# A fusion layer's prologue: branch order, a product test for low parts, and moved weight preparation

**Trace summary.** How to read it: one execution, slowest core, us unless ns; L and a number is a source line. 1 busy time by engine, 2 the same in 40 slices (tenths; PEclk the granted TensorE clock), 3 DMA queues, 4 the chain that set the end, 5 groups by cost and what they waited for, 6 DMA issues and landing times.

```text
span 1575.6 us, 40362 instructions
## 1 busy us (share of the span) xinstructions
PE 1535.7 (97%) x12075; PEld 1506.2 (96%) x12075; DVE 1139.0 (72%) x3048; ACT 958.3 (61%) x2751; POOL 799.3 (51%) x1574
## 2 busy tenths in 40 slices
PE   7799999999999999999999999999999999999987
PEld 7799999999999999999999999999999999999986
DVE  4677777777767777777777767777777777767774
ACT  5566665666656666665666656666665666656553
POOL 2256455455455456454455455456454465455453
PEclk9999999999999999999999999999999999999999
DMA  6112102121111211102121111211102121111100
GB/s 178 44 51 51 43 22 59 50 59 45 43 33 41 62 50 49 40 24 59 50 59 46 41 36 41 62 50 49 39 25 60 50 59 46 38 39 43 30 19 16
DMA packets 44274, 74.78 MB, mean 47 GB/s; under 512 B 7091, under 2 KB 41207, under 8 KB 41631
## 3 DMA queue, kind: packets, MB, share of 16 engines
q1 hardware_dynamic: 44234, 74.28, 18.0%
HBM read 47.85 MB, written 17.89 MB: 42 GB/s over the span
## 4 chain that ended last, share of the span: by engine, by line
PE 85%; DVE 5%; ACT 5%; issue 3%; POOL 0%; DMA 0%; DVEq 0%; SPq 0%; ACTq 0%; POOLq 0%
PE attention L646 13%; PE attention L647 13%; PE attention L648 12%; PE feed_forward L824 11%; PE feed_forward L825 10%; PE transposing L651 8%; PE feed_forward L856 6%; PE feed_forward L859 6%; PE transposing L707 3%; ACT z_norm L1165 2%; ACT patches_T_hi L1118 1%; PE attention L802 1%; DVE y L1468 1%; DVE x_T L1422 1%; DVE feed_forward_parts L1550 1%
## 5 line engine op out<-in xcount | busy, mean ns | idle before, releaser
L560 POOL TENSOR_TENSOR hid_T_lo<-feed_forward_parts,hid_T_hi 128x256 fp32r<-128x256 f32 (+1 forms) x384 | 295.8, 778 | 96.2 <-ACT hid_T_hi L1118 91.4
L1550 DVE TENSOR_TENSOR feed_forward_parts<-feed_forward_parts,feed_forward 128x256 f32<-128x256 f32 (+1 forms) x378 | 162.5, 430 | 91.6 <-PE feed_forward L825 79.8
L824 PE MATMUL feed_forward<-z_T_hi,w_up_T_hi 128*128 128x256 f32 (+1 forms) x756 | 220.6, 310 | 0.0
L824 PE MATMUL feed_forward<-z_T_hi,w_gate_T_hi 128*128 128x256 f32 (+1 forms) x756 | 213.9, 301 | 0.0
L1541 DVE SCALAR_TENSOR_TENSOR feed_forward_parts<-feed_forward_parts,feed_forward 128x256 f32<-128x256 f32 (+1 forms) x378 | 163.6, 433 | 66.7 <-ACT feed_forward_parts L1204 63.0
L856 PE MATMUL feed_forward<-w_down_T_hi,hid_T_hi 128*128 128x256 f32 (+1 forms) x846 | 208.7, 287 | 1.7 <-POOL hid_T_lo L560 1.7
L859 PE MATMUL feed_forward<-w_down_T_hi,hid_T_lo 128*128 128x256 f32 (+1 forms) x846 | 205.6, 283 | 0.0
L500 POOL TENSOR_TENSOR minus_mean<-mean_var,minus_one 128x2 f32<-128x2 f32 (+1 forms) x128 | 24.9, 194 | 356.0 <-DVE mean_var L1503 324.3
L825 PE MATMUL feed_forward<-z_T_lo,w_up_T_hi 128*128 128x256 f32 (+1 forms) x756 | 203.7, 288 | 0.0
L825 PE MATMUL feed_forward<-z_T_lo,w_gate_T_hi 128*128 128x256 f32 (+1 forms) x756 | 203.6, 288 | 0.0
L1118 ACT ACTIVATE hid_T_hi<-feed_forward_parts 128x256 fp32r<-128x256 f32 (+1 forms) x384 | 164.5, 428 | 64.3 <-DVE feed_forward_parts L1550 64.3
(11 more groups left out here) (201 smaller groups left out, 4854.5 us busy)
## 6 DMA issues: line engine op xcount, KB each, us to landing
raw_pixels<-in_x SPq DMA_DIRECT2D x31, 1176.0 KB
out_h<-result SPq DMA_DIRECT2D x64, 256.0 KB, 2.1
x_rem_stacked<-x_split_rem_hi SPq DMA_DIRECT2D x128, 32.0 KB, 1.9
h<-in_txt SPq DMA_DIRECT2D x64, 60.0 KB, 1.8
x_rem_stacked<-x_split_rem_lo SPq DMA_DIRECT2D x64, 32.0 KB, 1.9
raw_pixels<-in_x SPq DMA_DIRECT2D x2, 588.0 KB
h_rem_next<-in_txt SPq DMA_DIRECT2D x64, 17.0 KB
result<-x_norm_rem_next SPq DMA_DIRECT2D x16, 68.0 KB
```

Of the source, the lines that this page charges most:

```text
L560: nc.gpsimd.tensor_tensor(hidT[1][:, c, 0:ff_cols], hid[HID(m_par, c)][:, 0:ff_cols], hidT[0][:, c, 0:ff_cols].bitcast(F32), ALU.subtract) ...
L824: nc.tensor.matmul(dst, weights[0], right[0], start=start, stop=False)
L1550: nc.vector.tensor_tensor(hid[HID(m_par, c)][:, 0:ff_cols], ga[c % 2][:, 0:ff_cols], (bank or fb[(2 * c + 1) % 3])[:, 0:ff_cols], ALU.mult ...
```

**Timings so far.**

| | us |
|---|---|
| median of three runs (1577.6 to 1579.92) | 1577.6 |
| the profiled execution | 1577.55 |
| its span | 1575.6 |
| TensorE busy | 1535.7 (97%) |
| VectorE busy | 1139.0 (72%) |
| ScalarE busy | 958.3 (61%) |
| GpSimd busy | 799.3 (51%) |

**Task.**

```python
h = tok(x)                                   # patches (768) @ W_embed + b_embed + pos_embed
h = concatenate([h, txt], axis=1)            # (64, 273, 256)
def attn(n):                                 # n = layernorm(h)
    q, k, v = n @ Wq.T, n @ Wk.T, n @ Wv.T
    y = softmax(q @ k.T) @ v + n
    return y / norm(y, axis=-1)
h = h + attn(layernorm(h))
def ffn(n):                                  # weights are int32 / 127
    return (silu(n @ w_gate.T) * (n @ w_up.T)) @ w_down.T
return h + ffn(layernorm(h))
```

**Modification.**

- The test is `general == 0`, so the usual pipeline's code stands ahead of the general one's.
- The largest low part is no longer searched by three reductions over 1536 columns. TensorE multiplies each weight's low part by itself (12 products of 128 columns, summed in a PSUM bank), and VectorE reduces the 128 x 128 result. The products take three numbers among the weight groups (14 instead of 11).
- The product of the query and key weights is issued behind the first tokens' transposes and the second image's first embedding.
- The gate weights' conversion to float is done by VectorE instead of ScalarE.
- The text of image 1 is loaded in the prologue instead of in the first slot.
- In the first slot VectorE adds the normalised attention behind the test's reductions, not ahead of the pixel fills.

```diff
@@ -77,8 +77,8 @@
     USE_H = 0
     USE_X = 1
     BEFORE = USE_X + DC
-    WQK, WV, GATE, UP, DOWN = 0, 1, 2, 5, 8
-    W_GROUPS = 11
+    WQK, WV, GATE, UP, DOWN, GRAM = 0, 1, (2, 3, 4), (5, 6, 8), (9, 11, 12), (7, 10, 13)
+    W_GROUPS = 14
 
     def offsets(before, uses):
         size = {kind: len(names) for kind, names in uses.items()}
...
@@ -388,6 +393,7 @@
             sp.dma_start(bias[:, :], b_embed.rearrange("(o d) -> o d", o=1).to_broadcast([P, dim])
                          ).then_inc(pos_loaded, 16)
             load_text(0, 0)
+            load_text(1, 1)
             load_rem(0)
             sp.dma_start(wstage[0][:, 2 * DC * dim:3 * DC * dim].rearrange("p (c d) -> p c d", c=DC),
                          wv.rearrange("(c p) d -> p c d", p=P)).then_inc(w_loaded[2], 16)
...
@@ -440,9 +446,8 @@
                     sp.dma_start(raw[:, :], x_rows[bass.ds((s.k + 1) * px_rows, px_rows), :]
                                  ).then_inc(px_loaded, 16)
                 stack_x_rem(s)
-                if s.ahead:
-                    if above_zero(T * s.n):
-                        after(h2_done, T * s.n)
+                if s.ahead and s.kind != FIRST:
+                    after(h2_done, T * s.n)
                     load_text(s.n + 1, s.m_par)
                 if s.j == 0:
                     copy_rem(s)
...
@@ -665,14 +670,24 @@
                     done = turn(bank[:, i * P:(i + 1) * P], src, P)
                 done.then_inc(w_turned, 1)
 
-            def transpose_ffn(g):
-                i = (g - GATE) // 3
+            def transpose_ffn(groups, third):
+                i = (GATE, UP, DOWN).index(groups)
                 pe.wait_ge(w_float, i + 1)
-                rows, across = (HC, DC) if g < DOWN else (DC, HC)
+                rows, across = (DC, HC) if groups == DOWN else (HC, DC)
                 blocks = [w_ffn[i][:, (q * across + c) * P:(q * across + c + 1) * P]
                           for c in range(across) for q in range(rows)]
-                at = 4 * ((g - GATE) % 3)
-                transpose_group(g, blocks[at:at + 4])
+                transpose_group(groups[third], blocks[4 * third:4 * third + 4])
+
+            def gram(i, w, groups):
+
+                pe.wait_ge(w_split, groups[-1] + 1)
+                bank = w_bank(GRAM[i])
+                lo = flat(w)[1]
+                chunks = W_STAGE // P
+                for c in range(chunks):
+                    part = lo[:, c * P:(c + 1) * P]
+                    done = nc.tensor.matmul(bank[:, 0:P], part, part, start=c == 0, stop=c == chunks - 1)
+                done.then_inc(w_turned, 1)
 
             def first_fill(j):
                 lo, hi = FILL[j % 3]
...
@@ -903,6 +918,10 @@
             pe.wait_ge(we_split, 1)
             for f in range(DC):
                 embed_one(0, f, ab[f])
+            pe.wait_ge(consts_set, 1)
+            pe.wait_ge(first_emb_out, DC)
+            transpose_embedding(0, None, USE_H, USE_H % 2)
+            embed_one(1, 0, EMB)
             pe.wait_ge(w_loaded[0], 16)
             pe.wait_ge(w_loaded[1], 16)
             st = wstage[0]
@@ -913,10 +932,6 @@
                                             st[:, (DC + e) * dim:(DC + e + 1) * dim],
                                             start=e == 0, stop=e == DC - 1)
             done.then_inc(w_turned, 1)
-            pe.wait_ge(consts_set, 1)
-            pe.wait_ge(first_emb_out, DC)
-            transpose_embedding(0, None, USE_H, USE_H % 2)
-            embed_one(1, 0, EMB)
             pe.wait_ge(w_loaded[2], 16)
             transpose_group(WV, [st[:, (2 * DC + e) * dim + c * P:(2 * DC + e) * dim + (c + 1) * P]
                                  for c in range(DC) for e in range(DC)])
@@ -925,12 +940,12 @@
             keep_warm(fb[2], 8)
             for f in range(DC):
                 transpose_x(0, 0, 0, 0, f, USE_X + f, (USE_X + f) % 2)
-            transpose_ffn(GATE)
+            transpose_ffn(GATE, 0)
             pe.wait_ge(w_split, WQK + 1)
             project(0, 0, 0, 0, USE_X + DC, None)
-            transpose_ffn(GATE + 1)
+            transpose_ffn(GATE, 1)
             project(0, 1, 0, 0, USE_X + DC, None)
-            transpose_ffn(GATE + 2)
+            transpose_ffn(GATE, 2)
             pe.wait_ge(emb_out, DC)
 
             def first_slot(s):
...
@@ -944,28 +959,31 @@
                 transpose_embedding(1, None, s.use("h"), s.bank("h"))
                 for key in range(T + 1):
                     transpose_probs(n, key, s.use(f"probs{key}"), s.bank(f"probs{key}"))
-                transpose_ffn(UP)
-                transpose_ffn(UP + 1)
+                transpose_ffn(UP, 0)
+                transpose_ffn(UP, 1)
+                gram(0, wgT, GATE)
                 for f in range(DC):
                     weigh(n, s.j, s.quad, f, s.use("probs2") + 1)
                 for f in range(DC):
                     transpose_x(n + 1, s.m_par, s.next_j, s.next_quad, f, s.use(f"x{f}"), s.bank(f"x{f}"))
-                transpose_ffn(UP + 2)
+                transpose_ffn(UP, 2)
                 for t in range(T):
                     attend(n, t)
                 fills(0)
                 fills(1)
                 project(n + 1, 0, s.next_j, s.next_quad, s.use("x1") + 1, None)
-                transpose_ffn(DOWN)
+                transpose_ffn(DOWN, 0)
                 project(n + 1, 1, s.next_j, s.next_quad, s.use("x1") + 1, (y_done, T * n + T))
+                gram(1, wuT, UP)
                 fills(2)
-                transpose_ffn(DOWN + 1)
+                transpose_ffn(DOWN, 1)
                 fills(3)
-                transpose_ffn(DOWN + 2)
+                transpose_ffn(DOWN, 2)
                 fills(4)
                 fills(5)
+                gram(2, wdT, DOWN)
                 embed(0, s.use("fill5") + 1)
-                pe.wait_ge(w_lo_seen, 4)
+                pe.wait_ge(w_lo_seen, 1)
                 turn(fb[0][0:1, 0:P], lo_any[:, 0:1], P).then_inc(w_lo_seen, 1)
 
             def odd_slot(s, general):
...
@@ -1104,12 +1122,12 @@
                 last_down(images - 1, general)
 
             first_slot(Slot(FIRST, 0, 0, 0))
-            pe.wait_ge(w_lo_seen, 7)
+            pe.wait_ge(w_lo_seen, 4)
             general = pe.value_load(lo_flag[0:1, 0:1], min_val=0, max_val=1)
-            with pe.If(general != 0):
+            with pe.If(general == 0):
+                pipeline(False)
+            with pe.Else():
                 pipeline(True)
-            with pe.Else():
-                pipeline(False)
 
         @block.scalar
...
@@ -1230,23 +1248,21 @@
             act.wait_ge(consts_set, 1)
             for f in range(DC):
                 first_out(0, f)
+            first_out(1, 0)
             weights_hi(WQK)
-            first_out(1, 0)
             weights_hi(WV)
             first_out(1, 1)
             normalise_x_rem(0, None)
-            act.wait_ge(w_loaded[4], 16)
-            nc.scalar.activation(w_ffn[0], w_ffn[0].bitcast(I32), ACT.Copy).then_inc(w_float, 1)
             for f in range(DC):
                 x_tokens_hi(f, 0, USE_X + f, (USE_X + f) % 2)
-            weights_hi(GATE)
+            weights_hi(GATE[0])
             projection_hi(0, 0)
-            weights_hi(GATE + 1)
+            weights_hi(GATE[1])
             projection_hi(0, 1)
             for t in range(T):
                 x_part(0, 0, t)
             x_rem_part(0)
-            weights_hi(GATE + 2)
+            weights_hi(GATE[2])
 
             def first_slot(s):
                 n = s.n
...
@@ -1579,10 +1595,10 @@
                 dve.wait_ge(first_loaded[half], 16)
                 nc.vector.tensor_copy(PIX_TO(half, cols_), PIX_FROM(half, cols_)).then_inc(first_moved[1], 1)
 
-            def largest_lo(i, w, splits):
-                dve.wait_ge(w_split, splits)
-                nc.vector.tensor_reduce(lo_max[:, i:i + 1], flat(w)[1].bitcast(F32), AX_X, ALU.max,
-                                        apply_absolute_value=True).then_inc(w_lo_seen, 1)
+            def largest_square(i):
+                dve.wait_ge(w_turned, GRAM[i] + 1)
+                nc.vector.tensor_reduce(lo_max[:, i:i + 1], fb[GRAM[i] % len(fb)][:, 0:P], AX_X, ALU.max
+                                        ).then_inc(w_split, 1)
 
             for half in range(2):
                 first_move(half)
@@ -1601,13 +1617,15 @@
             h_statistics(0, 0, USE_H, 16, True, 0)
             weights_lo(WQK)
             weights_lo(WV)
+            dve.wait_ge(w_loaded[4], 16)
+            nc.vector.tensor_copy(w_ffn[0], w_ffn[0].bitcast(I32)).then_inc(w_float, 1)
             for f in range(DC):
                 x_tokens_lo(f, 0, 0, USE_X + f, (USE_X + f) % 2)
-            weights_lo(GATE)
+            weights_lo(GATE[0])
             projection_lo(0, 0)
-            weights_lo(GATE + 1)
+            weights_lo(GATE[1])
             projection_lo(0, 1)
-            weights_lo(GATE + 2)
+            weights_lo(GATE[2])
 
             def first_slot(s):
```

(62 more changed lines are left out.)

**Estimate beforehand.** TensorE (97% busy) was taken to bound the kernel behind the first slot, so an earlier pipeline start shortens the total one for one; 3 + 1 + 1 + 0.7 + 0.8 - 1 = 5.5, some 6 us, gave 1571.6 us (1567.5 to 1575.5).

**Effect.** Faster: a run takes 0.64% less time than it did.

| | before | changed |
|---|---|---|
| median of four runs, us | 1578.76 (1577.6 to 1581.73) | 1570.19 (1568.79 to 1571.2) |
| the profiled execution, us | 1577.55 | 1570.35 |
| its span, us | 1575.6 | 1568.5 |
| TensorE busy, us | 1535.7 (97%) | 1535.7 (98%) |
| VectorE busy, us | 1139.0 | 1135.5 |

The ratio is 0.9936 (95% interval 0.9925 to 0.9948): 0.64% faster, by which the gain is 10.1 us. The two medians differ by 8.6 us and the two profiled executions by 7.2 us. TensorE is busy for the same time in both profiles. Up to the first product of the feed-forward the changed kernel is 7.34 us ahead (61.26 instead of 68.60 us), so what went is time in the first 70 us in which TensorE stood or ran slowly.

A forecast was written before the change was run, and what follows sets the result against it.

The forecast's parts named there:

- The stop: Between flag and the branch's first product: usual code right behind the test cuts 4.64 us to about 1.5, 3 us gained.
- Its rival: At the branch: all 4.64 us are flag reading and stay; with all 36 products on the chain, about 1583 us; slower 0.04.
- The slow products behind the stop: Branch's first products, 0.23 us each against 0.13 later, over some 3.4 us: a shorter stop should save about 1 us.
- The conversion on VectorE: In the chain ahead of the flag: moving the gate's 1.37 us cast from ScalarE into VectorE's wait gains about 1 us.
- The eight products of the query and key weights: Weight product moved behind the tokens: TensorE still does it before the embedding ends, so nothing counted.
- The early text: Ahead of the flag, on VectorE: loading the second text early removes a 0.67 us wait, counted as 0.7 us.
- VectorE's relief and the test's products: Reductions and norms' addition leaving the chain gain about 0.8 us; last dozen products ahead of the embedding cost about 1 us.
- half a microsecond: In the sum: 5.5 us gained, some 6 us if the test's products keep the clock up.
- The sum: Whole kernel: 3 + 1 + 1 + 0.7 + 0.8 - 1 = 5.5 us gained, some 6 us if the products keep the clock up.

**Why the prediction was right, and which of its terms were not.**

**The main cause.** Some four fifths of the gain is the place of the usual pipeline's code. With the order of the branch alone changed, the kernel took 1572.42 us against 1579.72 (ratio 0.9948, 0.9932 to 0.9965), against 0.9936 for the whole change; by the interval the order's part could be from half of the gain to all of it. TensorE's stop between the flag and the first product fell from 4.64 to 1.04 us, and the products behind it ran at 0.13 us instead of 0.23.

What made up the stop is seen by setting side by side one profiled execution each of eight kernels, in us from its start. The two with the longest stops were also the longest executions of their kernels, so 7.01 and 10.18 us are not typical of them:

| kernel | next pixels' load issued | flag written | stop | first product |
|---|---|---|---|---|
| before: far code | 52.11 | 59.56 | 4.64 | 64.20 |
| before, twelve idle transposes ahead of the embedding | 52.00 | 58.70 | 4.47 | 63.17 |
| changed, old order, load earlier | 53.53 | 58.76 | 5.38 | 64.13 |
| changed, old order | 59.25 | 63.11 | 7.01 | 70.12 |
| before, load later | 59.50 | 61.36 | 10.18 | 71.54 |
| changed: falls through | 55.75 | 57.40 | 1.04 | 58.44 |
| before, order alone changed: falls through | 53.26 | 61.59 | 1.04 | 62.64 |
| changed, old order, general code left out: near target | 56.10 | 58.98 | 1.19 | 60.16 |

Falling through or jumping a few instructions costs 1.04 to 1.19 us, the flag's reading included. Jumping over the general pipeline costs about 4.5 us, and more the nearer to the flag the pixel load is issued: TensorE waits for a packet of code on the code's own queue, and the packet comes behind the load's data. In the kernel before it came about 1.9 us after the flag, with the later load 5.7 us after. Holding the load back in the kernel before, and nothing of the branch, made the median 3.1 us longer (ratio 1.0018, 1.0009 to 1.0027). (The trace doesn't say which engine a packet of code is for. That these are TensorE's is read from their place: one came in each of the five long stops, two in the longest, and none in the three short ones.) Where code is at hand the load doesn't matter: the changed kernel issues it 1.65 us before the flag and stops for 1.04 us. The Trainium skill ("Runtime: NRT & Kernel Launch", Instruction fetch mechanics) states that a taken branch to a target outside the window of code at hand forces a fetch by DMA before the engine goes on; the traces agree, with 3.3 to 3.6 us more than a near target or a fall-through. They also show the stop at 10.18 us where a data load lay over the branch.

**The stop: right, a little small.** The prediction took the stop to come from the usual code's lying behind the general one's, and gave 3 us for it, with a guess of 1.5 us for reading the flag. It was 3.6 us. Its rival, that all of the 4.64 us is the flag's reading, falls with the 1.04 us that are left. That the stop also grows with a data load over the branch was not foreseen.

**The slow products behind the stop: right, too small.** The prediction saw that slow products follow the stop, and gave 1 us for a shorter slow stretch. From the first product of the branch to the first of the feed-forward the changed kernel took 2.82 us (58.44 to 61.26), the one before 4.40 (64.20 to 68.60): 1.58 us. TensorE's timeline, before and then changed; in brackets the idle time since its last product, which holds the writing of the flag too:

```profile
64.20 0.54 PE L646 MATMUL attention<-x_T,xw_T_hi 128*128 128x274 f32 x1 [5.14 <-issue]
68.60 0.28 PE L824 MATMUL feed_forward<-z_T_hi,w_gate_T_hi 128*128 128x256 f32 x1
```

```profile
58.44 0.38 PE L651 MATMUL attention<-x_T,xw_T_hi 128*128 128x274 f32 x1 [1.55 <-issue]
61.26 0.28 PE L839 MATMUL feed_forward<-z_T_hi,w_gate_T_hi 128*128 128x256 f32 x1
```

In all five kernels with a stop of 4.47 us and more, the products behind it ran at 0.23 us, at the lower clock; in the three with a short one at 0.13 us.

**The conversion on VectorE: oversized.** The prediction gave 1 us for taking the gate weights' conversion (1.37 us) out of ScalarE's list. ScalarE's first token copy moved from 27.30 to 26.86 us, and 0.27 us of this is that the first pixels landed earlier in that execution (first copy at 5.84 instead of 6.11 us), so about 0.2 us is left. The failed step is that ScalarE alone held the tokens up: with the conversion gone it waits 0.65 us for TensorE's transposes. The eight products of the query and key weights, for whose move the prediction counted nothing, take 1.75 us on the chain before and after.

**The early text: came to nothing.** The prediction gave 0.7 us for the wait for image 1's text. VectorE did reach the second probabilities' low part 1.18 us sooner (37.68 instead of 38.86 us), but the first dozen of the test's products, 1.29 us, now stands on TensorE where that wait was. The product behind it started only 0.46 us sooner (39.42 instead of 39.88 us), of which 0.40 us was there already at the first probabilities' low part (36.27 instead of 36.67 us).

**VectorE's relief and the test's products: right only together.** The prediction had 0.8 us gained, by the long reductions and the norms' addition leaving VectorE's list, and 1 us lost, by the last dozen of the test's products ahead of the embedding. The last turn of pixels came 0.92 us sooner (51.43 instead of 52.35). The half of that which was gained behind 39.42 us falls in a stretch where the norms' addition, 0.79 us, is gone from the chain. The last dozen of the products took 1.55 us, so the embedding started 0.44 us sooner. But it then took 3.29 us instead of 5.02, at the high clock, which the prediction's sum had only as half a microsecond. That is also where executions differ: with the general code left out the embedding's first products ran slowly behind the same dozen, and with the old order put back the dozen itself took 2.47 us. What fixes the clock there stays open. With idle transposes in the place of the products, and the long reductions kept, the embedding took 3.3 us too, but the flag came only 0.86 us sooner, as VectorE's 3.33 us of reductions then bound it.

**The sum.** It was 5.5 to 6 us and 1571.6 us; between the two profiles it is 2.16 us up to the flag, 3.6 us for the stop and 1.58 us behind it, 7.34 us, and the median is 1570.19 us. That the sum came so near is in part luck: the 1.7 us of the conversion and the text all but failed to come, and a stop, a slow stretch and an embedding that were each worth more than foreseen made up for it. The rest, up to the 8.6 us between the medians and the 10.1 us of the ratio, lies in executions without a profile: the profiled one of before was a quick one, at a mean granted clock of 0.995 where 19 others had 0.991 at the median (the changed kernel's four had 0.996 to 0.998).

The prologue's moves are a small part: with the order undone no gain was left that is clear of noise (ratio 0.9997, 0.9987 to 1.0006), and there they also delay the pixel load onto the jump; with the load moved ahead again they gave 0.9985 (0.9976 to 0.9994), 2.4 us. The jump over the general code that the new order puts at the end shows nowhere: from the last product's end to the span's end it is 6.5 us in both profiles (1569.04 to 1575.6 before, 1562.01 to 1568.5 changed), and with the general code left out altogether the kernel took 1570.67 us, not less than the changed kernel's 1570.19.

**What to carry to other kernels.**

Where a test leads to two long pieces of code, put the usual path's right behind the test, and leave the rare one to be jumped to. Look for idle time named "issue" behind a branch, and price it together with the slow products that follow it. Before work is moved in a prologue, see who waits next: a wait removed on one engine was filled here by new work on another. A change of numbers that a DMA issuer waits on can move a large load onto another wait.

**What the runs showed of the hardware.**

- Behind a jump over the general pipeline a packet of code of 0.02 MB came 1.9 us after the flag in the kernel before. Where a load of 1176 KB lay over the jump it came only as the load ended, 4.4 and 5.7 us after the flag, and TensorE stood 7.01 and 10.18 us instead of 4.64.
- A taken branch to near code cost 0.15 us more than falling through (1.19 us in one execution, against 1.04 us in two).
- The same twelve 128-column products ahead of the embedding took 1.55, 1.56, 1.88 and 2.47 us in the profiled executions of four kernels whose TensorE has the same instructions ahead of them. The embedding behind them ran at the high clock in the first two, in part at the low one in the third (0.33 us a product, then 0.18), and in the fourth at the low one for most of it (granted clock 0.50 from 56 to 60 us).
